# Products that nobody reads ahead of the first exponential, and the rows of images 8 to 15 loaded inside the attention loop

## The chip, the cores and the metric

The kernel runs on one core of one Trainium2 chip. The metric is the device time of one execution in microseconds (us); lower is better. PE is TensorE, DVE is VectorE, ACT is ScalarE, POOL is GpSimd, and SP is the engine that here only issues transfers.

## What is computed

The input is one x of 16 images with 256 channels. A state-space kernel turns it into tokens h (16 images, 256 tokens, 256 columns). Then one transformer block follows: attention with 16 heads of 16 columns, and a feed-forward part with one shared and 16 routed experts.

```python
h = tok(log_dt, inv_A_real, A_imag, B_ri, x, 256)            # 16 x 256 x 256
n = layernorm(h)
q, k, v = split(n @ W_qkv + b_qkv)                           # 16 heads of 16
h = h + softmax(q @ k.T / 4) @ v @ W_out + b_out
n = layernorm(h)
h = h + n + mlp(n, shared) + top2_of_16_experts(n, router)   # capacity 1.25
```

## The kernel before

Three blocks follow each other on all engines: `make_tokens`, `attend` and `experts`. Each ends with a barrier for all engines. The change touches `attend` alone.

`attend` works image by image. For image n, PE transposes the normalised rows (`x_transposed`, into bank X), ACT and DVE split the result into a high and a low part (`x_hi`, `x_lo`), and PE multiplies with the weights (`q_or_k`, 12 products of 256 columns each for q and for k, and `values`, 12 for v). Each such product is a weight load of 128 columns and a matmul. ACT and DVE split q and k again (`q_or_k_hi`, `q_or_k_lo`, tile `raw`). Then 12 transfers of 128 KB (`stack_half`, three for q and three for k, in two halves s=0 and s=1) restack them into `split`, from SBUF to SBUF.

Scores are computed twice for each pair of heads. The first pass (L1078) only gives each row's maximum, which DVE reduces (`maxima`, L916), POOL splits (`split_max`), PE transposes (`max_transposed`), ACT copies (`max_copy`), and SP writes into `split` by two small transfers (`max_rows`). The second pass (L1082) gives scores less maximum to ACT's exponential (L849). The first pass runs AHEAD = 10 pairs before the second. An image has NP = 8 pairs. So ten pairs of first-pass scores stand before the first exponential: all eight of image 0 and two of image 1. In this text they are pairs 0 to 9. First-pass scores of one pair are four products into two banks; PE may write a bank again when DVE has reduced it.

What stands ahead of the loop over images (`for c in LOOPS`) is written out by hand on each engine and is called the prologue here: on PE the lines from `x_transposed(0)` to `pairs(6, AHEAD)`, three images' q, k and v and the ten pairs. In the prologue bank POB takes q, Y takes k and S2B takes v. Bank S2B + 1 is not used until the first exponential's scores.

SP issues its transfers in program order on one queue. First come the rows h of image 0, of images 1 to 3 and of 4 to 7, then six small transfers of constants, then `stack(0, 0)` and `stack(0, 1)`. Then `load` brings the rows of images 8 to 11 and 12 to 15, each as two transfers of 512 KB (line 610), then `stack(1, 0)`, `stack(1, 1)`, `max_rows(0, 0)` and `stack(2, 0)`. ACT issues three transfers itself: the q half s=0 of image 0. In the loop, round c issues `max_rows(c, 1)`, `stack(c + 2, 1)`, `max_rows(c + 1, 0)`, the store of y for image c - 2, and `stack(c + 3, 0)`, each behind its wait.

Who needs the rows of image 8 and later: DVE's `row_stats(c + 5)` at the last pair of round c, with a wait for `h_loaded` at image 8 (round 3) and at image 12 (round 7).

POOL's order in round 0 is: normalise image 4 (it needs the transposes of image 3, which PE issues after the first pair of the round), add the bias, build the router's constants (`router.constants`), then `split_max(1, 0)`, for which PE waits in the round's fourth pair (i = 3).

The waits that order the first pass against DVE, and what each pair waits for:

```python
if one: need(pe, s1_max, 2 * p1 + k - 1)
if two: need(pe, p_ready, 2 * p2 + k - 1)
if j1 % 4 in (0, 2): pe.wait_ge(stk[n1 % 2][s1], stacked(n1))
if i % 4 == 0: pe.wait_ge(mrow[c % 2][i // 4], 32 * (c // 2 + 1))
```

Of the kernel before, what the change touches and what calls it, by code (L numbers as in the profile page):

```python
# [360 lines left out]
class AttentionWeights:  # L361
# [30 lines left out]
    def load(self, sp):  # L392
        W_qkv, b_qkv, W_out, b_out = self.dram
        D = self.D

        def wl(dst, src, slow=False):
            sp.dma_start(dst, src, allow_slow_non_contiguous=slow).then_inc(self.loaded, 16)

        wl(self.qkv_raw, W_qkv.rearrange("(t p) n -> p t n", p=P))
        wl(self.wo_raw, W_out.rearrange("(t p) n -> p t n", p=P))  # L400
        for w in range(2):
            wl(self.bq_rows[2 * w:2 * w + 2].rearrange("s (h k) -> s h k", h=2),
               b_qkv[D * w:D * w + D].rearrange("(h s k) -> s h k", h=2, s=2))
        wl(self.bv[:], b_qkv[2 * D:3 * D].rearrange("(t p) -> p t", p=P), slow=True)
        wl(self.bo_rows, b_out.partition_broadcast(P))
# [53 lines left out]
def attend(nc, h_dram, weights, ident, bank_all, psum, h_tok, y_t, y_dram, wide_r, raw, router, shared_w):  # L459
# [6 lines left out]
    S, C, D = h_dram.shape  # L466
# [9 lines left out]
    S2B, POB, X, Y, Z, S1B = 0, 2, 3, 4, 5, 6  # L476
    TT, TS, STT = nc.vector.tensor_tensor, nc.vector.tensor_scalar, nc.vector.scalar_tensor_tensor
    mm = nc.tensor.matmul
# [11 lines left out]
    def real(n):  # L490
        return 0 <= n < C

    def need(eng, done, n):
        if n > 0:
            eng.wait_ge(done, n)

    def where(p):

        g = p // 2
        return g % 2, 4 * (g // 2) + 2 * (p % 2)  # L500

    with ExitStack() as ctx:
# [6 lines left out]
        def sems(name, n):  # L509
            return [sem(f"{name}{i}") for i in range(n)]  # L510
# [6 lines left out]
        def qs(n):  # L517
            return stack_of(n, 0)

        def ks(n):  # L520
            return stack_of(n, 1)

        def qk(n, which, part):
# [4 lines left out]
        pr, wqk, wv, wo, bq, bias_rows = (weights.pr, weights.wqk, weights.wv, weights.wo, weights.bq,  # L528
                                          weights.bias_rows)
# [20 lines left out]
        h_loaded = sems("h_loaded", 4)  # L550
# [37 lines left out]
        def stacked(n):  # L588

            return 96 * (n // 2 + 1)  # L590

        def stack_half(eng, n, s, which):

            t = (qs, ks)[which](n)
            for slot, part in enumerate(((0, 0, 1), (0, 1, 0))[which]):
                r0 = 64 * s + 16 * slot
                eng.dma_start(t[r0:r0 + 16].bitcast(F32),
                              qk(n, which, part)[:, s * S:(s + 1) * S].bitcast(F32)).then_inc(stk[n % 2][s], 16)
# [3 lines left out]
        @block.sync  # L602
        def _(sp):
            h_v = h_dram.rearrange("(t p) c d -> p t c d", p=P)
            n = C // 4

            def load(c0, c1, done):

                for t in range(QT):
                    sp.dma_start(h_tok[:, QT * c0:QT * c1].rearrange("p (c t) d -> p t c d", t=QT)[:, t],  # L610
                                 h_v[:, t, c0:c1]).then_inc(done, 16)

            def stack(n, s):

                if s == 0:
                    for done in (q_hi, q_lo, k_hi, k_lo):
                        sp.wait_ge(done, 2 * n + 2)
                need(sp, s2_ps, 2 * (NP * (n - NB) + (6, 8)[s]))
                if (n, s) != (0, 0):
                    stack_half(sp, n, s, 0)  # L620
                stack_half(sp, n, s, 1)

            def max_rows(n, f):

                sp.wait_ge(m_copied, 2 * n + f + 1)
                for s in range(2):
                    sp.dma_start(qs(n)[64 * s + K1:64 * s + K2, 4 * f:4 * f + 4].bitcast(F32),
                                 mp[8 * s:8 * s + 8, f].bitcast(F32)).then_inc(mrow[n % 2][f], 16)

            load(0, 1, h_first)  # L630
            load(1, n, h_loaded[0])
            load(n, 2 * n, h_loaded[1])
            sp.wait_ge(pool_const, 3)
            for b in range(NB):
                for s in range(2):
                    sp.dma_start(ks(b)[64 * s + K1:64 * s + K2].rearrange("p h (a s) -> p (h a) s", s=64).bitcast(F32),
                                 minus[:].unsqueeze(1).to_broadcast([2, NP * S // 64, 64])).then_inc(k_ones, 16)
            stack(0, 0)
            stack(0, 1)
            load(2 * n, 3 * n, h_loaded[2])  # L640
            load(3 * n, C, h_loaded[3])
            stack(1, 0)
            stack(1, 1)
            max_rows(0, 0)
            stack(2, 0)

            for c in LOOPS:
                if real(c):
                    max_rows(c, 1)
                if real(c + 2):  # L650
                    stack(c + 2, 1)
                if real(c + 1):
                    max_rows(c + 1, 0)
                u = c - 2
                if real(u):
                    sp.wait_ge(y_ready, u + 1)
                    sp.dma_start(y_dram[bass.ts(u, S), :].rearrange("(t p) d -> p t d", p=P),
                                 y[:]).then_inc(router.y_stored, 16)
                if real(c + 3):
                    stack(c + 3, 0)  # L660
                if c == C - 1:
                    sp.wait_ge(stk[0][0], stacked(C - 2))
                    sp.wait_ge(stk[0][1], stacked(C - 2))
                    shared_w.load(sp, E, 0, sw_loaded)
            sp.wait_ge(router.y_stored, 16 * C)
# [371 lines left out]
        def _(pe):  # L1037
# [16 lines left out]
            def scores(c, i):  # L1054

                p1, p2 = NP * c + i + AHEAD, NP * c + i
                n1, j1 = p1 // NP, p1 % NP
                s1, h1 = where(j1)
                s2, h2 = where(i)
                one, two = real(n1), real(c)  # L1060
                if one:
                    if j1 % 4 in (0, 2):
                        pe.wait_ge(stk[n1 % 2][s1], stacked(n1))
                if two:
                    if p2 == 0:
                        pe.wait_ge(k_ones, 16 * 2 * NB)
                        pe.wait_ge(v_ready, EARLY)
                    if i % 4 == 0:
                        pe.wait_ge(mrow[c % 2][i // 4], 32 * (c // 2 + 1))
                for k in range(2):  # L1070
                    if one:
                        need(pe, s1_max, 2 * p1 + k - 1)
                    if two:
                        need(pe, p_ready, 2 * p2 + k - 1)
                    for q in range(QT):
                        if one:
                            r = slice(64 * s1, 64 * s1 + K1)
                            last1 = mm(psum[S1B + k][:, q * S:(q + 1) * S], qs(n1)[r, h1 + k, q * P:(q + 1) * P],  # L1078
                                       ks(n1)[r, h1 + k], start=True, stop=True)
                        if two:  # L1080
                            r = slice(64 * s2, 64 * s2 + K2)
                            last2 = mm(psum[S2B + k][:, q * S:(q + 1) * S], ks(c)[r, h2 + k, q * P:(q + 1) * P],  # L1082
                                       qs(c)[r, h2 + k], start=True, stop=True)
                    if one:
                        last1.then_inc(s1_ps, 1)
                    if two:
                        last2.then_inc(s2_ps, 1)
# [42 lines left out]
            def x_transposed(n):  # L1130
                pe.wait_ge(xn_ready, n + 1)
                need(pe, xt_lo, n)
                need(pe, v_ready, n if n > EARLY else 0)
                four(X, xn).then_inc(xt_ps, 1)

            def first_q(n):
                pe.wait_ge(xt_hi, n + 1)
                pe.wait_ge(xt_lo, n + 1)
                need(pe, q_lo, 2 * n)
                q_or_k(n, 0, q_ps)  # L1140

            def first_k(n):
                need(pe, k_lo, 2 * n)
                q_or_k(n, 1, k_ps)

            def first_v(n):
                need(pe, v_ready, n)
                values(n)

            def pairs(first, end):  # L1150
                for p in range(first, end):
                    scores(*divmod(p - AHEAD, NP))

            x_transposed(0)
            first_q(0)
            first_k(0)
            x_transposed(1)
            first_v(0)
            first_q(1)
            first_k(1)  # L1160
            pairs(0, 2)
            first_v(1)
            x_transposed(2)
# [8 lines left out]
            for c in LOOPS:  # L1172
                a, d, t, u = c + 3, c + 1, c - 1, c - 2
# [890 lines left out]
```

## Time and profile before

| what | us |
|---|---|
| median of three runs | 923.39 |
| lowest and highest run | 922.7 and 933.41 |
| the profiled execution, device time | 929.31 |
| its span, first to last instruction | 927.6 |
| mean granted TensorE clock in it | 0.914 |

The granted clock is given as a share of full speed: 1.00 is 2.4 GHz and 0.50 is 1.2 GHz. Starts in the rows are microseconds from the start of the span. "Idle before" in brackets is how long that engine had waited and what ended the wait. A busy time of matmuls is modelled up to the end of the last one; so rows of PE that follow without a gap may overlap by some tenths.

### The profile page before, as it was taken

To read this page: it belongs to the slowest core of one execution; us is meant where nothing else is said; L and a number is where in the kernel's file an instruction comes from. 1 tells how busy PE (TensorE), PEld (TensorE's weight loads), DVE (VectorE), ACT (ScalarE), POOL (GpSimd) and SP (SyncE) were. 2 spreads that over 40 slices of the span, in tenths; PEclk is the share of its full clock that TensorE was granted. 3 is DMA by queue.
4 is the path that set the end of the run, shared out by engine and by line. 5 is a ranking of instruction groups with operands and counts; after the bars stand their busy time and mean duration, and the time that the engine had idled before them with its cause. 6 is when DMAs were issued, how large, how long until landed. Compare 5 with 4: busy or idle time off the path is not lost. (4 is left out here: it accounts for less than half of the span.)

```text
span 927.6 us, 19439 instructions
## 1 busy us (share of the span) xinstructions
PE 803.4 (87%) x7195; PEld 695.9 (75%) x7195; DVE 642.5 (69%) x1310; ACT 451.2 (49%) x941; POOL 518.1 (56%) x700
## 2 busy tenths in 40 slices
PE   3245448999999999999897699999999999999977
PEld 3245447767777677777665578999999999999767
DVE  6999545688888988888744586664654645643697
ACT  4111121476766666666553223555655655554321
POOL 1999132335454446664575844346656656633795
PEclk9566675699999999999988799999999999999999
DMA  9532369675666566555220301343354444411565
GB/s 318 199 69 48 70 140 180 80 98 83 99 105 100 82 100 88 83 83 82 49 72 12 105 1 58 104 147 126 127 168 133 129 161 132 150 65 52 171 200 197
DMA packets 94820, 103.53 MB, mean 112 GB/s; under 512 B 26280, under 2 KB 81160, under 8 KB 94728
## 3 DMA queue, kind: packets, MB, share of 16 engines
q1 hardware_dynamic: 86616, 80.92, 39.4%
q0 software_dynamic: 7680, 20.98, 7.0%
q8 instruction: 58, 0.95, 0.5%
q10 hardware_dynamic: 432, 0.39, 0.2%
q14 instruction: 34, 0.28, 0.1%
HBM read 45.02 MB, written 31.46 MB: 82 GB/s over the span
## 5 line engine op out<-in xcount | busy, mean ns | idle before, releaser
L1670 PE MATMUL bank<-xt,split 128*128 128x320 f32 (+5 forms) x1476 | 251.1, 327 | 14.4 <-DVE hf L1889 8.1
L1670 PEld LDWEIGHTS bank<-xt,split 128*128 128x128 f32 (+1 forms) x1476 | 224.9, 182 | 29.7 <-DVE hf L1889 9.8
L916 DVE TENSOR_REDUCE mx<-bank 128x2 f32<-128x512 f32 x256 | 164.6, 685 | 43.6 <-PE bank L1078 43.2
L1889 DVE TENSOR_TENSOR hf<-bank,sg 128x320 f32<-128x320 f32 (+5 forms) x123 | 63.6, 517 | 142.9 <-ACT sg L1789 140.8
L849 ACT ACTIVATE pr<-bank 128x512 f32<-128x512 f32 x256 | 139.7, 598 | 42.2 <-PE bank L1082 41.1
L1939 POOL DMA_INDIRECT pair_rows_scratch<-yb,pair_of x80 | 78.4, 980 | 93.7 <-ACT yb L1768 74.5
L1701 PE MATMUL bank<-split,hid 128*128 128x256 f32 (+1 forms) x1008 | 126.1, 284 | 0.7 <-DVE h_tok L1923 0.7
L1701 PEld LDWEIGHTS bank<-split,hid 128*128 128x128 f32 (+1 forms) x1008 | 122.9, 191 | 1.5 <-issue 0.9
L1932 POOL DMA_INDIRECT xg<-y_scratch,row_of x80 | 92.1, 1151 | 54.4 <-issue 23.5
L1789 ACT ACTIVATE sg<-bank 128x320 f32<-128x320 f32 (+5 forms) x123 | 56.7, 461 | 129.2 <-PE bank L1670 126.3
L1078 PE MATMUL bank<-split 48*128 48x256 f32 x512 | 105.0, 322 | 14.9 <-DVE mx L916 9.7
L1078 PEld LDWEIGHTS bank<-split 48*128 48x128 f32 x512 | 74.2, 196 | 42.7 <-issue 17.5
L1082 PE MATMUL bank<-split 50*128 50x256 f32 x512 | 103.4, 318 | 1.6 <-ACT pr L849 1.6
L352 PE MATMUL bank<-w_pow,g_all 64*64 64x64 f32 x1024 | 39.4, 344 | 50.3 <-DVEq L278 50.3
L352 PEld LDWEIGHTS bank<-w_pow,g_all 64*64 64x64 f32 x1024 | 38.4, 247 | 51.4 <-issue 51.4
L1082 PEld LDWEIGHTS bank<-split 50*128 50x128 f32 x512 | 72.7, 193 | 4.6 <-ACT pr L849 3.4
L1744 ACT ACTIVATE hid<-hf 128x320 fp32r<-128x320 f32 (+5 forms) x123 | 60.1, 488 | 28.0 <-DVE hf L1889 28.0
L686 POOL TENSOR_TENSOR vare<-mv,eps 128x2 f32<-128x2 f32 x32 | 6.3, 197 | 118.5 <-DVE mv L883 118.5
L1098 PE MATMUL bank<-pr,va 128*32 128x256 f32 x1024 | 71.6, 399 | 0.1
L1823 DVE TENSOR_TENSOR hid<-hf,hid 128x320 fp32r<-128x320 f32 (+5 forms) x123 | 65.4, 532 | 3.0 <-ACT hid L1744 0.3
L1043 PE MATMUL bank<-xt,wqk 128*128 128x256 f32 x360 | 55.5, 309 | 2.8 <-DVE xt L900 2.1
L1043 PEld LDWEIGHTS bank<-xt,wqk 128*128 128x128 f32 x360 | 49.7, 210 | 7.3 <-issue 2.8
(215 smaller groups left out, 1351.0 us busy)
## 6 DMA issues: line engine op xcount, KB each, us to landing
split<-raw SPq DMA_DIRECT2D x189, 128.0 KB, 4.8
pair_rows_scratch<-zero SPq DMA_DIRECT2D x4, 2048.0 KB, 15.4
raw<-pair_rows_scratch SPq DMA_DIRECT2D x32, 256.0 KB, 3.0
raw<-in_L_ffn_w_gate_dram SPq DMA_DIRECT2D x16, 352.0 KB, 3.7
raw<-in_L_ffn_w_up_dram SPq DMA_DIRECT2D x16, 352.0 KB, 4.3
h_scratch<-h_out SPq DMA_DIRECT2D x32, 128.0 KB, 2.8
y_scratch<-y SPq DMA_DIRECT2D x16, 256.0 KB, 2.7
raw<-in_L_ffn_w_down_dram SPq DMA_DIRECT2D x16, 256.0 KB, 4.8
```

The source lines that it names most:

```text
L352: last = nc.tensor.matmul(psum[2 * b + s][64 * j:64 * j + 64, q * LB:(q + 1) * LB], g_all[h, r, :, :, g * GP + 2 * q + j].rearrange("p c a ...
L849: A_(pr[:, 2 * (i % 4) + k].rearrange("p t s -> p (t s)"), psum[S2B + k], ACT.Exp, scale=SCALE).then_inc(p_ready, 1)
L916: nc.vector.tensor_reduce(mx[:, :, 2 * j + k], psum[S1B + k].rearrange("p (t s) -> p t s", t=QT), AX.X, ALU.max).then_inc(s1_max, 1)
L1043: last = mm(out, l, r, start=(k == 0), stop=(k == len(pairs) - 1))
L1078: last1 = mm(psum[S1B + k][:, q * S:(q + 1) * S], qs(n1)[r, h1 + k, q * P:(q + 1) * P], ks(n1)[r, h1 + k], start=True, stop=True)
L1082: last2 = mm(psum[S2B + k][:, q * S:(q + 1) * S], ks(c)[r, h2 + k, q * P:(q + 1) * P], qs(c)[r, h2 + k], start=True, stop=True)
L1098: last = mm(psum[POB][32 * j:32 * j + 32, (g % 2) * S:(g % 2 + 1) * S], va[:, n % NV, kt, 17 * h:17 * h + 32], pr[:, h % 8, kt], start=(kt ...
L1670: last = mm(psum[bank + q % 2][0:FW[f], 0:cw], gu[:, l, dt, g, f * P:f * P + FW[f]], x_view(i, r)[:, dt, c0:c0 + cw], start=(m == 0), stop ...
L1701: last = mm(psum[DB + q % 2][:, (s % 2) * D:(s % 2 + 1) * D], hid[0:FW[f], i % 2, l, f, s * P:(s + 1) * P], dn[0:FW[f], r, f], start=(m == ...
L1823: TT(hid[0:FW[f], i % 2, 1, f, c0:c0 + cw], hf[0:FW[f], q % 2, 0:cw], hid[0:FW[f], i % 2, 0, f, c0:c0 + cw].bitcast(F32), ALU.subtract).th ...
L1932: G.indirect_dma_start(xg[:, n % 2, s], None, y_dram, bass.IndirectOffsetOnAxis(ap=row_of[:, NS * n + s:NS * n + s + 1], axis=0)).then_inc ...
L1939: G.indirect_dma_start(y2_dram, bass.IndirectOffsetOnAxis(ap=pair_of[:, NS * n + s:NS * n + s + 1], axis=0), yb[:, s], None).then_inc(sent ...
```

## The change

A helper `busy(n)` issues n products of 512 columns, each with its weight load, into bank S2B + 1, from `wqk` and `wv`. They wait for nothing, and nobody reads their output. 19 of them stand at PE's start of `attend`, 8 after the transposes of image 0, 8 after v of image 0, 10 after k of image 1, and 3 ahead of each of the ten pairs: 75 in all. On SP's queue the two `load` calls for images 8 to 11 and 12 to 15 move from between `stack(0, 1)` and `stack(1, 0)` to the top of rounds 1 and 4.

```diff
             stack(0, 0)
             stack(0, 1)
-            load(2 * n, 3 * n, h_loaded[2])
-            load(3 * n, C, h_loaded[3])
             stack(1, 0)
             stack(1, 1)
             max_rows(0, 0)
             stack(2, 0)
 
             for c in LOOPS:
+                if c in (1, 4):
+                    load((2 + c // 4) * n, (3 + c // 4) * n, h_loaded[2 + c // 4])
                 if real(c):
                     max_rows(c, 1)
...
             def pairs(first, end):
                 for p in range(first, end):
+                    busy(3)
                     scores(*divmod(p - AHEAD, NP))
 
+            def busy(n):
+
+                for _ in range(n):
+                    mm(psum[S2B + 1], wqk[:, 0, 0, 0].rearrange("p r h -> p (r h)"),
+                       wv[:, 0].rearrange("p t n -> p (t n)"), start=True, stop=True)
+
+            busy(19)
             x_transposed(0)
+            busy(8)
             first_q(0)
             first_k(0)
             x_transposed(1)
             first_v(0)
+            busy(8)
             first_q(1)
             first_k(1)
+            busy(10)
             pairs(0, 2)
             first_v(1)
             x_transposed(2)
```

## Rows read from the trace of the kernel before

**Rows 1.** The page: busy time of PE, and the granted clock in 40 slices.

```profile
PE 803.4 (87%) x7195; PEld 695.9 (75%) x7195; DVE 642.5 (69%) x1310; ACT 451.2 (49%) x941; POOL 518.1 (56%) x700
...
PEclk9566675699999999999988799999999999999999
```

**Rows 2.** Windows: busy us of each engine (instructions), granted clock, DMA share, GB/s.

```profile
160.00:180.00 20.00, 18.76 (x105) 14.09 (x104) 12.72 (x21) 7.99 (x16) 7.57 (x26) 0.56 0.80 95
...
200.00:220.00 20.00, 20.00 (x212) 15.16 (x212) 17.88 (x40) 14.35 (x29) 10.08 (x20) 1.00 0.68 95
```

**Rows 3.** Timeline of PE, from the start of the attention block to pair 0.

```profile
121.87 1.11 PE L1050 MATMUL bank<-ident,xn 128*128 128x128 f32 x4 [10.84 <-DVE xn L935]
124.48 5.43 PE L1043 MATMUL bank<-xt,wqk 128*128 128x256 f32 x24 [1.50 <-DVE xt L900]
129.74 0.61 PE L1050 MATMUL bank<-ident,xn 128*128 128x128 f32 x4
...
133.44 3.11 PE L1043 MATMUL bank<-ot,wqk 128*128 128x256 f32 x24 [1.71 <-ACT ot L788]
139.02 0.73 PE L1078 MATMUL bank<-split 48*128 48x256 f32 x4 [2.47 <-DMA split<-raw]
```

**Rows 4.** Windows around two rises of the clock, same columns.

```profile
128.00:130.00 2.00, 2.00 (x13) 2.00 (x12) 1.06 (x3) 0.31 (x2) 1.28 (x1) 0.56 0.00 0
...
522.00:527.00 5.00, 5.00 (x14) 3.98 (x15) 2.92 (x11) 1.84 (x3) 5.00 (x9) 0.63 1.03 338
```

**Rows 5.** Chain of waits that ended last: twelve products of 512 columns, in the experts' block.

```profile
552.95 2.83 PE bank L1670 x12
```

**Rows 6.** Timeline of DVE and ACT, between the transposes of images 0 and 1 and q.

```profile
126.50 1.68 DVE L935 TENSOR_SCALAR xn<-h_tok,mv,rstd 128x256 f32<-128x256 f32 x2 [1.15 <-POOL rstd L687]
...
128.29 0.87 DVE L906 SCALAR_TENSOR_TENSOR raw<-bank,bq,raw 128x256 fp32r<-128x256 f32 x2
...
132.02 0.60 ACT L788 ACTIVATE ot<-bank 128x512 fp32r<-128x512 f32 x1 [1.23 <-issue]
```

**Rows 7.** Timeline of SP's queue and ACT's: issues of transfers.

```profile
116.21 2.91 SPq L610 DMA_DIRECT2D h_tok<-h_scratch  x6
...
130.01 0.66 ACTq L597 DMA_DIRECT2D split<-raw  x1
...
138.10 3.59 SPq L610 DMA_DIRECT2D h_tok<-h_scratch  x4
```

**Rows 8.** Windows of 1 us: the last two columns are DMA share and GB/s.

```profile
145.00:146.00 1.00, 0.89 (x4) 0.50 (x3) 0.00 (x0) 0.74 (x2) 0.00 (x0) 0.50 1.07 330
...
162.00:163.00 1.00, 0.64 (x3) 0.50 (x2) 0.99 (x2) 0.00 (x0) 0.00 (x0) 0.50 1.11 125
...
169.00:170.00 1.00, 1.00 (x6) 0.67 (x6) 0.49 (x1) 0.58 (x2) 0.10 (x1) 0.50 0.25 34
```

**Rows 9.** Timeline of PE and DVE, from pair 2 to pair 8.

```profile
145.50 1.22 PE L1078 MATMUL bank<-split 48*128 48x256 f32 x4
...
151.73 2.51 PE L1043 MATMUL bank<-xt,wqk 128*128 128x256 f32 x12
...
155.95 1.97 DVE L916 TENSOR_REDUCE mx<-bank 128x2 f32<-128x512 f32 x3
...
162.44 1.39 PE L1078 MATMUL bank<-split 48*128 48x256 f32 x4 [0.36 <-DVE mx L916]
...
163.28 1.29 DVE L916 TENSOR_REDUCE mx<-bank 128x2 f32<-128x512 f32 x2 [0.29 <-PE bank L1078]
```

**Rows 10.** Timeline from the first exponential to PE's transposes in the fourth pair of round 0.

```profile
168.24 1.13 ACT L849 ACTIVATE pr<-bank 128x512 f32<-128x512 f32 x2 [6.67 <-PE bank L1082]
...
169.90 1.04 POOL L701 TENSOR_TENSOR xn<-h_tok,mv 128x512 f32<-128x512 f32 x1 [3.57 <-PE bank L1050]
...
175.87 0.36 POOL L716 TENSOR_TENSOR ms<-mx,ms 128x8 fp32r<-128x8 f32 x2
178.03 0.39 PE L1121 MATMUL bank<-ident,ms 128*16 128x128 f32 x2
```

## The prediction

> **What bounds the kernel now.** I read the page first. PE is busy 87% of the span, and its clock row stands at 9 nearly everywhere but in slices 2 to 8, which are 23 to 185 us [rows 1]. Everything the change touches lies in there, so I asked for windows. From 160 to 180 us PE was busy 18.76 of 20 us at a mean clock of 0.56; from 200 to 220 it was busy 20.00 of 20 at 1.00 [rows 2]. So PE sets the time once the loop runs, and a microsecond saved ahead of it should reach the end. What sets the time in the prologue is not one engine. The timeline shows PE waiting 10.84 us for the first normalised rows, 1.50 and 1.71 us for the parts of xt, and 2.47 us for the first stacked tile; between the waits it runs mostly at 1.2 GHz (granted clock 0.50) [rows 3, 8]. The DMA columns show the third party: from about 132 us to 169 us, in each window of 1 us that I asked for, the share is about 1.1, that is full, and only after 169 us does it fall to 0.25 [rows 8]. There are two rates in it: 330 GB/s and more between 145 and 151 us, and 125 GB/s around it. The first is the load of rows (issued from 138.10 on [rows 7], served in its turn), four transfers of 512 KB (2.1 MB; at 0.330 MB/us it would be 6.4 us, and the stretch lasts 6.1); the second are the stacks, 0.131 MB by 0.125 MB/us, 1.05 us each.
>
> **The price of a product, at either clock.** Twelve products of 512 columns at the full clock took 2.83 us, 0.236 us each [rows 5]. 24 of 256 columns took 3.11 us at the full clock (0.13 each) and 5.43 us at half (0.226 each) [rows 3]; a product of 512 columns at half clock is not in a clean row, so it is twice 0.218, the second figure without its last drain: 0.44 us. As bounds I keep 0.24 and 0.45.
> The Trainium skill, page "TensorE: Matmul & The Clock Gate", section "Back-to-back issue gap", gives some 131 ns for a product of 512 columns in a stream of load and matmul. By that rule the 13 products in a row below would cost 1.7 us and not 3.1, and the start of pair 0 would be left to the transfer; the trace says 236, and it decides. The same page, section "PE-mode transpose", says the full clock does not engage for transposes. By that, every step with transposes would stay at 1.1 us, and the sum below would be 0.5 us smaller. The trace has four transposes in 1.11 us at half clock and in 0.61 us at full clock [rows 3], so I take them as halved.
>
> **The 19 at the start.** The block begins at about 116.2 us, where SP issues its first transfer [rows 7], and the rows are ready at 121.8 [rows 3], so there are 5.6 us of idle time to fill. How soon does the clock rise? Under the 24 products from 124.48 it rose at some 129.8 (0.56 in the window 128 to 130), after 5.3 us. In the experts' block it rose within 522 to 527: mean 0.63, so for the last 1.3 us, after 3.7 us [rows 4]. With 3.7 to 5.3 us at 0.44 each, 8.5 to 12 products are slow, and the other 10.5 to 7 take 0.236 each: the group lasts 6.2 to 7.0 us and ends at 122.4 to 123.2. That is 0.5 to 1.3 us late; I take 0.9. If the clock never rises it is 8.4 us, 2.7 late.
>
> **From there to pair 2: I expect nothing.** The transposes now take 0.6 instead of 1.1 and end at 123.4 (before 122.98). The 8 products (1.9 us) hold PE until 125.3, while xt's parts are ready at 124.8; q and k then take 3.1 us instead of 5.4 and end at 128.4 instead of 129.9. But the transfers of image 0 don't wait for PE's k alone. DVE does `normal(1)` (126.50, for 1.68 us) before q's low part (128.29, ready at 129.16) [rows 6], and that chain starts at `x_lo(0)`, which comes 0.4 later. So q's low part is ready at 129.6, and ACT's first issue comes at 129.7 instead of 130.01 [rows 7]: 0.3 us earlier. From then the queue is full with twelve stacks (12.6 us) until the load began at 145 [rows 8]. Pair 2 needs the half s=1, the last of the twelve, so it starts at 145.2 instead of 145.50 [rows 9]. What PE gains in between (pair 1, v of image 1, transposes) ends in this wait. Pair 0 is even some 0.3 late: ACT issues its three transfers before `x_hi(1)` at 132.02 [rows 6], so q and k of image 1 start at 133.1 as before within 0.3, end at 136.2, and 13 products (3.1 us) lead to 139.3 against 139.02. If the first groups are on time the gain here is up to 1 us; if they are late, minus 1.
>
> **From pair 2 to the first exponential: 6.0 us.** Now PE and DVE alternate, and before they did so mostly at half clock (0.50 at 145 and at 162) [rows 8]. DVE reduces a pair in 1.29 us and waits 0.3 each time for PE, so pairs follow each other in 1.6 us [rows 9]. At full clock a pair costs PE 3 x 0.236 + 4 x 0.13 = 1.2 us, so DVE is the bound, and a pair takes 1.3 to 1.4.
> - Pairs 2 and 3: 145.2 to 147.1. q of image 2, 12 x 0.13 = 1.6: 148.7. The two transposes of the maxima wait for DVE's last maximum and POOL's 0.8: 149.5. k: 1.6, to 151.0, against 154.24 before (151.73 + 2.51) [rows 9]. Gained: 3.2.
> - DVE starts the maxima of pair 4 at 1.7 us after k, as before (154.24 to 155.95) [rows 9], because it first makes q's and k's low parts: 152.7. Two pairs at 1.3, PE done with pair 5 at 154.3. v: 1.6, to 155.9. Before, the pair at 162.44 is pair 7, so pair 6 started 1.6 earlier, at 160.9 [rows 9]. Gained: 5.0.
> - Three products, pair 6, and DVE's first maximum at 157.1. Four pairs; PE is let go for the first exponential's scores after the first maximum of pair 9, 7 x 0.65 + 0.2 = 4.7 us later: 161.8. Exponential at 162.2 instead of 168.24 [rows 10]. Gained: 6.0.
>
> Is the DMA queue ready by then? The scores of the first exponential need `stack(1, 1)` and, behind it on the queue, `max_rows(0, 0)`. Today `stack(1, ...)` waits 6.1 us for the load. Without the load its twelve transfers run from 145 to 157.6 and the two small ones land by some 159, 3 us before 161.8. With the load still there, this would be 165. So the second part of the change is worth 3 of the 6 us, and without the first part it would be worth nothing: PE itself only arrives 0.8 us ahead of 168.24 [rows 10].
>
> **Round 0: 2.5 us more.** The clock stayed at half until some 177.5 us, since from 160 to 180 the mean is 0.56: 2.4 us at 1.00 [rows 2]. At full clock PE would reach the transposes of the fourth pair in about 5.6 us instead of 10.6. POOL stands in the way: it starts at 169.90, when the transposes of image 3 are done, and has the maxima split at 176.23 [rows 10], 6.3 us later. After the change it starts at 161.8 + 0.5 + 0.6 + 0.15 = 163.05 and is done at 169.4; PE's transposes run at 169.5 instead of 178.03. So 8.5 us are gained in all, and from there both kernels run at full clock.
>
> **The load in the loop.** Rounds 1 and 4 get 1 MB each, 3.1 us of the queue. The queue is 0.68 busy there [rows 2], and the rows are needed two and three rounds later, at about 20 us a round. Behind the load on SP stands `max_rows(c, 1)`, which waits for ACT anyway, and for which PE waits in the fifth pair of the round. It follows `stack(c + 2, 0)`, whose six transfers end at about the time when the round starts. Price: 0, at most 3 us each.
>
> **Sum.** The profiled execution of 929.31 us (span 927.6) less 8.5 is 920.8. That execution is 5.9 us above the median of the runs shown. Against the median: 923.39 - 8.5 = 914.9.
>
> **Rivals.**
> - *The queue or ACT takes the place of PE, and little is left.* If the stacks of images 0 and 1 start later, or small transfers take long to land, the first exponential is set by `max_rows(0, 0)`, and the overshoot of the first groups (0.9 and 0.3 us) is all that is added. For it: the queue is full for 37 us. Against: 3 us of slack by my count. It gives 2 to 4 us: 920.4. Chance 0.17.
> - *The clock doesn't hold: slower.* A pair then costs PE 3 x 0.44 + 4 x 0.22 = 2.2 us against 1.6 now: +5.5 for ten pairs. The 19 add 2.7; the two groups of 8 take 3.5 where PE waited 1.5 and 1.7, +3.8; the 10 take 4.4 against 2.5, +1.9. Together 13.9: 937.3. It decides when the clock is at half as the pairs start; the products cost more than they give as soon as three of them exceed DVE's 0.3 us of idle and the work of PE isn't faster. For it: from 168 to 177 PE was busy nearly without a gap and was still granted half [rows 2]. Against: it rose twice under dense products. Chance 0.08.
> - *The late load makes PE wait.* Two times up to 3 us in rounds 1 and 4, seen as idle time before L1078 by DMA. It gives a gain of 3 to 5: 919.4. Chance 0.07.
> - *More comes back*, if the first group ends on time and the whole chain of image 0 moves ahead: 11 to 14 us, 911. Chance 0.08.
>
> The forecast, a gain of 6 to 11, has 0.60. The likeliest is 914.9. A measurement of this kernel tells about 2% from no change, which is 18.5 us; no case reaches it by its sum. The range is 908.5 to 921.5, which leaves out the slower case and a little of the others. Faster by over 2%: 0.03; within 2%: 0.94; slower: 0.03.
>
> **What would show it.** Right: clock 1.00 from about 121 us through the first exponential and on; that exponential near 162; the DMA share falling below 1 near 164; pair 0 and pair 2 within 0.5 us of where they were; PE waiting about 2 us for POOL in the fourth pair of round 0; no idle time of PE by DMA in rounds 1 and 4. Wrong: slices at half clock among the ten pairs, the first exponential released by the queue, or pair 2 shifted by over 1.5 us.

## The result, and the profile after

The change is faster by a little less than forecast: 922.76 us (median of 20 runs) against 927.84 us for the kernel before in the same comparison, ratio 0.9929 with a 95% interval of 0.9906 to 0.9952. The median given before the prediction, 923.39 us, was that of three runs and came out 4.4 us below that of twenty; on its scale the ratio makes 916.8 us (914.7 to 919.0). Forecast were 914.9 and a gain of 8.5 us; measured by the ratio are 6.6 us, with an interval of 4.4 to 8.7. The plain quotient of the two medians is 0.9945, a gain of 5.1 us, within that interval. The change stays within 2%. The ratios in this document leave out runs over 1.5% above the fastest of their kernel: a few of the kernel before, and one of 2548.5 us of the variant e8 below, of which nothing more is known.

The profiled execution took 927.43 us, with a span of 925.7. It is the slowest of the change's 20 runs, so it shows less of the gain than most. In it, the attention block began 1.42 us later than in the profile before (SP's first issue at 117.63 instead of 116.21 [rows 7]), in a part that the change doesn't touch. From here on, "block time" is a time less that first issue.

The first view is the timeline of the changed kernel, PE and the first transfers of ACT and SP. L1158 are the products that nobody reads.

```profile
117.63 2.91 SPq L610 DMA_DIRECT2D h_tok<-h_scratch  x6
...
117.66 6.20 PE L1158 MATMUL bank<-wv,wqk 128*128 128x512 f32 x19 [5.22 <-PEq L67]
123.70 0.60 PE L1050 MATMUL bank<-ident,xn 128*128 128x128 f32 x4
...
130.37 1.96 ACTq L597 DMA_DIRECT2D split<-raw  x3
...
139.81 0.73 PE L1078 MATMUL bank<-split 48*128 48x256 f32 x4
...
146.17 0.74 PE L1078 MATMUL bank<-split 48*128 48x256 f32 x4 [1.22 <-DMA split<-raw]
...
148.50 2.93 PE L1043 MATMUL bank<-xt,wqk 128*128 128x256 f32 x12
...
159.75 0.98 PE L1158 MATMUL bank<-wv,wqk 128*128 128x512 f32 x3
160.65 0.81 PE L1078 MATMUL bank<-split 48*128 48x256 f32 x4
```

Up to the first exponential the landmarks in block time are these. The forecast ones are the prediction's less 116.2.

| landmark | before | forecast | change |
|---|---|---|---|
| transposes of image 0 begin | 5.7 [rows 3] | 6.2 to 7.0 | 6.1 |
| ACT's first stack | 13.8 [rows 7] | 13.5 | 12.7 |
| pair 0 | 22.8 [rows 3] | 23.1 | 22.2 |
| pair 2 | 29.3 [rows 9] | 29.0 | 28.5 |
| first exponential | 52.0 [rows 10] | 46.0 | 48.3 |
| transposes of maxima, fourth pair of round 0 | 61.8 [rows 10] | 53.3 | 58.4 |

Up to pair 2 nothing is gained but 0.8 us, where 0.3 were forecast. Between pair 2 and the first exponential 5.7 us were forecast and 3.0 came. In round 0, forecast with 2.5, nothing came. Two views say why. The first is DVE's and ACT's timeline, the second the windows of the clock.

```profile
159.62 1.29 DVE L916 TENSOR_REDUCE mx<-bank 128x2 f32<-128x512 f32 x2 [1.04 <-PE bank L1078]
161.19 1.29 DVE L916 TENSOR_REDUCE mx<-bank 128x2 f32<-128x512 f32 x2 [0.28 <-PE bank L1078]
162.90 1.29 DVE L916 TENSOR_REDUCE mx<-bank 128x2 f32<-128x512 f32 x2 [0.41 <-PE bank L1078]
...
165.89 1.32 ACT L849 ACTIVATE pr<-bank 128x512 f32<-128x512 f32 x2 [6.80 <-PE bank L1082]
```

```profile
144.00:146.00 2.00, 0.95 (x6) 0.46 (x4) 0.90 (x3) 0.93 (x2) 0.00 (x0) 1.00 1.15 127
146.00:148.00 2.00, 1.83 (x9) 1.29 (x9) 1.29 (x2) 0.00 (x0) 0.00 (x0) 1.00 1.13 126
148.00:150.00 2.00, 2.00 (x11) 1.82 (x11) 1.29 (x2) 0.00 (x0) 0.32 (x2) 0.61 1.13 115
```

```profile
165.00:168.00 3.00, 2.75 (x16) 2.03 (x18) 2.08 (x4) 1.56 (x3) 0.26 (x1) 0.58 0.00 0
168.00:171.00 3.00, 3.00 (x20) 2.13 (x19) 2.65 (x5) 2.49 (x6) 2.84 (x3) 0.50 0.00 0
174.00:177.00 3.00, 3.00 (x32) 1.44 (x29) 2.17 (x5) 1.61 (x5) 0.06 (x1) 0.71 0.77 117
```

First, a pair still takes 1.6 us. DVE starts the maxima of pairs 6, 7 and 8 at 159.62, 161.19 and 162.90 with 0.28 and 0.41 us of waiting for PE ahead of the last two, as it did before [rows 9]. PE is busy all the while: three products take 0.9 us, from 159.75 to 160.65, and they stand between the bank that DVE has freed and the scores that PE writes into it next. Second, the clock stays at 1.00 through most of the prologue, but not in two places. It falls at some 148.4 us, after PE has waited 1.22 us for pair 2's transfer, so q of image 2 takes 2.93 us instead of 1.6. And it falls at about 165.5 us, just as the first exponential's scores begin, and is back only at 175.7. In the kernel before it was back at some 177.5 us, 9.3 us after its first exponential; here it is 9.8 us after. So the first half of round 0 ran at half clock in both.

### The profile page after: what moved, and what is told of

The parts are those of the page before. It is cut to its first block and busy times, and to the rows that moved or that the text cites. A ratio compares the mean times of both kernels' runs of the same rounds, so it can differ in the third digit from the quotient of the medians.

```text
span 925.7 us, 19589 instructions
## 1 busy us (share of the span) xinstructions
PE 812.6 (88%) x7270; PEld 699.5 (76%) x7270; DVE 642.6 (69%) x1310; ACT 450.6 (49%) x941; POOL 518.3 (56%) x700
## 5 line engine op out<-in xcount | busy, mean ns | idle before, releaser
L849 ACT ACTIVATE pr<-bank 128x512 f32<-128x512 f32 x256 | 139.7, 598 | 43.4 <-PE bank L1082 42.0
L1078 PE MATMUL bank<-split 48*128 48x256 f32 x512 | 101.1, 312 | 10.6 <-DVE mx L916 6.1
L1078 PEld LDWEIGHTS bank<-split 48*128 48x128 f32 x512 | 71.0, 188 | 39.4 <-issue 18.9
L1043 PE MATMUL bank<-xt,wqk 128*128 128x256 f32 x360 | 52.3, 297 | 1.3 <-DVE raw L906 0.7
L1043 PEld LDWEIGHTS bank<-xt,wqk 128*128 128x128 f32 x360 | 46.6, 198 | 5.5 <-issue 2.8
```

Of the source, the lines that this page charges most:

```text
L849: A_(pr[:, 2 * (i % 4) + k].rearrange("p t s -> p (t s)"), psum[S2B + k], ACT.Exp, scale=SCALE).then_inc(p_ready, 1)
L1043: last = mm(out, l, r, start=(k == 0), stop=(k == len(pairs) - 1))
```

## The experiments

I read three stretches of every trace: the prologue (SP's first issue in the block to the first exponential, L849), round 0 (to the first exponential of image 1) and round 1 (to that of image 2). The last column is the timed ratio to the kernel before.

| kernel | prologue | round 0 | round 1 | ratio, 95% interval |
|---|---|---|---|---|
| before | 52.0 | 19.0 | 17.9 | |
| before again | 50.6 | 19.1 | 17.9 | 0.9989 (0.9956 to 1.0021) |
| change | 48.3 | 19.4 | 18.5 | 0.9929 (0.9906 to 0.9952) |
| change again | 48.0 | 16.9 | 18.6 | 0.9918 (0.9894 to 0.9941) |
| e1 products only | 49.5 | 17.9 | 17.9 | 0.9983 (0.9949 to 1.0017) |
| e2 late load only | 51.2 | 18.8 | 18.4 | 0.9996 (0.9964 to 1.0027) |
| e3 one per pair | 49.5 | 18.2 | 18.6 | 0.9964 (0.9935 to 0.9992) |
| e4 round 0 filled | 48.1 | 17.8 | 18.6 | 0.9946 (0.9916 to 0.9975) |
| e5 none per pair | 47.1 | 18.3 | 18.5 | 0.9954 (0.9922 to 0.9986) |
| e6 pair products only | 49.0 | 18.2 | 18.5 | 0.9946 (0.9919 to 0.9972) |
| e7 load behind max_rows | 48.1 | 16.9 | 19.3 | 0.9953 (0.9927 to 0.9979) |
| e8 load in rounds 2 and 5 | 48.2 | 19.4 | 17.9 | 0.9977 (0.9939 to 1.0015) |
| e9 two per pair, round 0 | 46.3 | 17.1 | 17.9 | 0.9940 (0.9901 to 0.9980) |
| e10 last pairs free | 47.7 | 21.9 | 17.9 | 0.9983 (0.9955 to 1.0011) |

The ratios don't rank the variants: the intervals are 4 to 7 us wide and most overlap. They rest on 12 runs of most variants, 11 of e8, 7 of e5 and 6 of the change again. The reasons below rest on the stretches, each from a single execution. The prologue of the kernel before differs by 1.4 us between its two executions, so a smaller difference is read as an effect only where a wait or the clock in the trace shows it.

**Each part by itself.** e1 keeps the products and puts the load back:

```diff
+            load(2 * n, 3 * n, h_loaded[2])
+            load(3 * n, C, h_loaded[3])
             stack(1, 0)
...
-                if c in (1, 4):
-                    load((2 + c // 4) * n, (3 + c // 4) * n, h_loaded[2 + c // 4])
```

> The 75 products, with the rows of images 8 to 15 loaded where they were before. I read three stretches of the trace: prologue (SP's first issue in the attention block to the first exponential: before 52.0 us, change 48.3), round 0 (first exponential to that of image 1: 19.0, 19.4) and round 1 (on to image 2: 17.9, 18.5). Theory: the queue was about to take PE's place; with the load back, stack(1, 1) and max_rows(0, 0) land some 6 us later, at 47.5 to 48.5 us of the block, so the prologue is 48.3 to 49.5, 0 to 1.2 above the change, and PE waits for a transfer ahead of the first exponential. Round 1 is 17.9 again. Rival: the moved load is worth the 3 us that the prediction gave it, prologue 51 or more. Second rival: it is worth nothing, 48.3 and no wait by DMA.

e2 is the kernel before with the load moved as in the change.

> The moved load alone, no products. Theory: the load lies off the path in the kernel before, since PE came to the first exponential's scores without waiting for a transfer; prologue 52.0, round 0 19.0, round 1 18.5 by a wait of 0.6 us for max_rows(1, 1) behind the load. In all 0.6 us slower than before. Rival: the six us of queue time were on the path, prologue 50 or less.

The timeline of PE in e1 shows the wait ahead of the first exponential's scores; there is none by DMA in the change.

```profile
164.38 0.38 PE L1078 MATMUL bank<-split 48*128 48x256 f32 x1 [2.34 <-DMA split<-raw]
```

PE was held 2.34 us by the queue, and the prologue is 49.5 us. The fair comparison is with executions of the change's prologue that also had the clock up late (e7 and e4, where the 19 products took over 7 us as in e1): 48.1. So the moved load is worth 1.4 us in the prologue and takes 0.7 back in round 1 (17.9 in e1). The rival of 3 us is out. In e2 the prologue, 51.2, lies between the two executions of the kernel before, so the load moved alone is worth nothing that shows there, and round 1 is 0.5 us longer. The timed ratios of e1 and e2 both have 1 in their intervals: neither part alone is faster clear of noise. That e1 is timed some 5 us above the change is not seen in its three stretches, which add up to 85.3 us, between the change's two executions (86.2 and 83.5).

**The products ahead of the pairs.** e3 has one per pair instead of three, e5 none, and e6 those alone without the 45 in groups:

```diff
             def pairs(first, end):
                 for p in range(first, end):
-                    busy(3)
+                    busy(1)
```

> One product ahead of each pair instead of three. In the change a pair still took 1.6 us, with DVE idle 0.28 us a pair behind PE. Theory: the three products (0.9 us) stand between DVE's release and its next scores and hold DVE up; with one the pair takes 1.3 to 1.4 us, the prologue 46 to 47 us (1.3 to 2.3 below the change), if the clock stays at 1.00. Rival: one is too few, the clock falls to 0.50 in the ten pairs, a pair takes 1.6 again and the prologue is 48.3 to 49.5.

> The change with the 45 products in four groups ahead of the pairs, and none ahead of the pairs. Theory: the four groups alone move only what ends in the wait of pair 2, and without the pair products the clock is 0.50 from pair 2 on for most of the time; prologue 50 to 51 us (change 48.3, and 51.2 with the moved load alone), pair 2 at 28.5 to 29.5 of the block. Rival: the first groups are what counts, since they lift the clock early; prologue 48.3 to 49.

```diff
-            busy(19)
             x_transposed(0)
-            busy(8)
             first_q(0)
...
-            busy(10)
```

> The change with the 30 products ahead of the pairs and without the 45 in groups. Theory: pair 2 starts at 29.0 to 29.3 as in the kernel before, from there it goes as in the change (19.7 us to the first exponential), prologue 48.7 to 49.3, so the 30 bring nearly all of the gain. Rival: without the groups the clock is not up when the pairs start and three slow products a pair cost 0.5 us each; prologue 51 or more.

e5 is the surprise: its prologue is the second shortest of all, 47.1 us, shorter than the change's. Its timeline of DVE, and its windows:

```profile
157.90 3.99 DVE L916 TENSOR_REDUCE mx<-bank 128x2 f32<-128x512 f32 x6 [0.31 <-PE bank L1078]
162.18 1.29 DVE L916 TENSOR_REDUCE mx<-bank 128x2 f32<-128x512 f32 x2 [0.29 <-PE bank L1078]
```

```profile
156.00:159.00 3.00, 2.45 (x18) 2.06 (x17) 2.59 (x7) 0.60 (x1) 0.00 (x0) 1.00 1.10 127
161.00:164.00 3.00, 2.40 (x13) 2.01 (x12) 2.36 (x5) 0.15 (x1) 1.16 (x4) 0.52 0.53 62
164.00:167.00 3.00, 3.00 (x20) 1.80 (x18) 1.98 (x4) 2.42 (x5) 1.41 (x2) 0.50 0.00 0
```

With nothing between them, three pairs take 3.99 us at the full clock, 1.33 each, and the view shows no wait of DVE's among them: that is the figure which the prediction wanted with the products in. The clock rose again there without them, as k of image 2 ran (150.9 us); it fell at 161 us, and the pair at 162.18 has its 0.3 us of idle back. That fall costs e5 in round 0 (18.3, against 16.9 where the clock stays up). My expectation of 50 to 51 was wrong. The rival came nearer, though it too had 48.3 at least. The series of DVE's maxima shows what products ahead of a pair cost while the clock is at 1.00. Both runs are described further down. The first line is e10, where three pairs of four have none (four pairs in 5.28 us); the others are e9 with two (3.04 us from pair 6 to pair 8):

```profile
157.56 5.28 DVE L916 TENSOR_REDUCE mx<-bank 128x2 f32<-128x512 f32 x8 [1.01 <-PE bank L1078]
...
156.58 2.62 DVE L916 TENSOR_REDUCE mx<-bank 128x2 f32<-128x512 f32 x4 [0.78 <-PE bank L1078]
159.62 2.58 DVE L916 TENSOR_REDUCE mx<-bank 128x2 f32<-128x512 f32 x4 [0.42 <-PE bank L1078]
```

That is 1.3 us a pair with none, 1.5 with two and 1.6 with three. In e3 the rival's prologue came, 49.5, and the reason has something of both: pairs 6 and 7 started 1.3 us apart, then the clock fell at about 162 us. Its prologue also carries a late first group (the 19 took 7.1 us), so the 49.5 isn't all due to the one product. e6 came in at 49.0, within the range expected, but not by the way expected. Its pairs 0 and 1 started 2.2 us apart, as their products ran at half clock, and pair 2 came at 30.5 us of the block instead of 29.0 to 29.3. From there it took 18.5 us and not 19.7, since the clock was at 1.00 under q of image 2 and stayed there for all the pairs that followed. In this one execution the 30 alone bring some two thirds to three quarters of the prologue's gain, and not nearly all.

**Round 0.** e4 adds products in round 0:

```diff
                     scores(c, i)
+                    if c == 0 and i < 3:
+                        busy(2, Y)
                     if i == 0:
...
+                        if c == 0:
+                            busy(4, Y)
                         if real(d):
                             max_transposed(d, 0)
```

> The change, plus ten more products nobody reads in round 0 (two after the scores of each of the first three pairs, four ahead of the transposes of maxima in the fourth), into the bank Y that nobody uses there. Theory: round 0 runs at half clock because PE without the products is not dense enough for the chip to grant the full one; with them the clock is 1.00 and round 0 takes 16.3 to 17.3 us against 19.4, 2 to 3 us faster. Rival: the clock holds but POOL's chain or ACT sets the round, 18.5 to 19.4. Second rival: the clock falls all the same and the ten products cost 3 to 4 us more.

> The change once more, beside its variants on one chip. The profile of the change showed only 2.8 us gained within the attention block up to round 2, but the timed runs 6.6. Theory: the clock's falls and rises are at other places in each execution, and the profiled one was an unlucky one: it fell at 31 us of the block and again just after the first exponential. Here round 0 is between 17.8 and 19.4 and the prologue 47.5 to 49.5, ratio 0.990 to 0.997. Rival: the difference of 4 us lies outside the block.

In e4 the clock is 1.00 from 6 us of the block to the end of round 1, and round 0 takes 17.8, outside the ranges of all three theories. In the second execution of the change round 0 takes 16.9 with no product in it, less than the 17.8 to 19.4 that I expected of it; its prologue and its ratio are in the ranges. The windows of that execution, and PE's timeline at the fourth pair:

```profile
162.00:165.00 3.00, 2.51 (x19) 1.73 (x18) 2.75 (x5) 1.08 (x2) 0.37 (x1) 1.00 0.03 3
165.00:168.00 3.00, 2.58 (x22) 1.78 (x23) 2.74 (x6) 2.95 (x7) 2.72 (x3) 1.00 0.00 0
```

```profile
171.59 0.38 PE L1121 MATMUL bank<-ident,ms 128*16 128x128 f32 x2 [0.84 <-POOL ms L716]
```

So the same kernel has two round 0s: 19.4 us where the clock falls at its start (the change, e8) and 16.9 where it stays (change again, e7). e8 and e7 differ from the change only in later transfers. Where it stays, PE waits 0.84 us for POOL, the wait that the prediction put there. So e4 doesn't show that its products held the clock: e7, with the same prologue, kept it without any. It shows their cost, about 1 us against a round in which the clock holds by itself.

**Where the late load goes.** e7 puts it behind `max_rows(c, 1)`, e8 into rounds 2 and 5.

```diff
-                if c in (1, 4):
-                    load((2 + c // 4) * n, (3 + c // 4) * n, h_loaded[2 + c // 4])
+                if c in (2, 5):
+                    load((2 + c // 5) * n, (3 + c // 5) * n, h_loaded[2 + c // 5])
```

> The change with each late load behind max_rows(c, 1) instead of ahead of it. Theory: round 1 took 18.5 us instead of 17.9 because max_rows(1, 1) stood behind the load on the queue, and PE waited 0.64 us at the fifth pair; behind it the wait is gone and round 1 takes 17.9. The other stretches stay. Rival: the load then delays stack(3, 1) or max_rows(2, 0) instead, and round 1 or 2 is 0.5 us or more longer.

> The change with the two late loads one round later each (rounds 2 and 5; the rows are needed in rounds 3 and 7). Theory: it was round 1 alone that had no room for the load, because the restacking of image 3 comes late there; round 1 takes 17.9 us instead of 18.5, round 2 stays at 18.9. Rival: the wait moves along with the load, round 1 17.9 and round 2 19.5.

The first line is the change in round 1, the second is e7 at the first pair of round 2; both are PE's timeline.

```profile
194.15 0.35 PE L1078 MATMUL bank<-split 48*128 48x256 f32 x1 [0.64 <-issue]
```

```profile
199.22 0.38 PE L1078 MATMUL bank<-split 48*128 48x256 f32 x1 [1.34 <-DMA split<-raw]
```

In e7 the wait at the fifth pair of round 1 is gone, and one of 1.34 us for the restacking takes its place: 19.3 us, the rival. In e8 round 1 is back at 17.9 and round 2 is 18.9 as everywhere, so the later place is free within these rounds. That e8 was timed at 0.9977 has another place in its trace, below.

**Two combinations.** e9 has two products a pair but eight ahead of pair 2, and six around the first two pairs of round 0; e10 leaves pairs 7 to 9 without and has e4's ten in round 0. Both have e8's load.

```diff
-                    busy(3)
+                    busy({2: 8}.get(p, 2))
...
+                    if (c, i) == (0, 0):
+                        busy(2, Y)
                     scores(c, i)
+                    if c == 0 and i < 2:
+                        busy(2, Y)
```

> Loads in rounds 2 and 5; two products a pair instead of three, but eight ahead of pair 2, where PE waited 1.3 us for the queue; two ahead of the first exponential's scores and two behind each of the first two pairs' scores of round 0. Theory: two products fit into the time that DVE takes for a pair, so a pair takes 1.3 to 1.4 us and the clock stays at 1.00 throughout; prologue 46.5 to 47.3, round 0 17.0 to 17.6, round 1 17.9, together 81.4 to 82.8 (change 83.5 and 86.2 in two executions). Rival: the clock falls with two as it did with one; prologue 48 or more.

```diff
-                    busy(3)
+                    busy((3, 3, 8, 3, 3, 3, 3, 0, 0, 0)[p])
```

> Loads in rounds 2 and 5; three products a pair for pairs 0 to 6 (eight ahead of pair 2), none for pairs 7 to 9, and the ten products in round 0. Theory: the last three pairs take 1.3 us each instead of 1.6, and the products in round 0 lift or hold the clock; prologue 47.0 to 47.5, round 0 17.8, round 1 17.9. Rival: the clock falls in the last pairs, at about 45 us, and takes until the middle of round 0 to rise; round 0 19 or more.

e9 is the best by its trace: 81.3 us for the three stretches, against 83.5 and 86.2 for the change and 88.9 and 87.5 for the kernel before. Its clock is 1.00 from 3 us of the block through all three stretches. That the expected sum came (to 0.1 us) is not due to the reason given, as a pair still took 1.5 us and not 1.3 to 1.4; what it has against the change is q of image 2 at full clock (1.68 us instead of 2.93), less time per pair, and round 0 at full clock. Its time, 0.9940, can't be told from the change's. e10 shows the price of a product at the wrong moment. Its clock fell at 47.2 us of the block, behind the free pairs and ahead of the first exponential. In the change and e8, which have no free pairs, it fell at 47.8 to 47.9, so the fall need not come from the free pairs. The ten products then ran at half clock, and round 0 is the longest of all, 21.9 us. PE's timeline there (the 1.22 us include the last drain; the next instruction starts after 1.02 us, against 0.58 us behind such a pair in e4):

```profile
163.62 1.22 PE L1158 MATMUL bank<-wv,wqk 128*128 128x512 f32 x2
166.78 1.22 PE L1158 MATMUL bank<-wv,wqk 128*128 128x512 f32 x2
```

**What differs between executions of one kernel.**

> The kernel before once more, for a second profile of it. Theory: its prologue is 51 to 52 us and its round 0 18.5 to 19.5 in each execution, since PE is never dense enough there; what lies behind round 1 differs by some us between executions of one kernel. Rival: it has lucky executions too, with round 0 at 17 us. The ratio holds 1.

The kernel before had 50.6 and 19.1: the theory held but for a few tenths. I also measured from the first copy of y_t (L824, image 0) to the eleventh: 209.8 to 210.0 us in all fourteen traces. So nothing that these kernels change shows there. From the eleventh copy to the end of the block it is 82.2 (e2) to 92.6 us (e8), in no relation to the products. The windows of e8 show a fall of the clock late in the block:

```profile
435.00:440.00 5.00, 4.29 (x36) 2.35 (x35) 4.48 (x14) 2.73 (x6) 0.00 (x0) 0.70 0.31 70
445.00:450.00 5.00, 4.84 (x36) 2.72 (x32) 2.52 (x6) 1.54 (x3) 3.29 (x8) 0.50 0.15 46
```

The same windows of the change's second execution are at 1.00. Over the whole part, from the eleventh copy to the end of the block, the time goes with the mean clock: from 82.2 us at 0.91 to 92.6 us at 0.74, with departures of a microsecond or two from that order among the fourteen traces. The lines are e8, the kernel before and e2; the clock is the third number from the end:

```profile
430.03:522.59 92.56, 78.65 (x590) 56.48 (x590) 51.44 (x127) 40.25 (x83) 48.69 (x85) 0.74 0.18 39
...
433.57:519.54 85.97, 69.36 (x590) 49.89 (x590) 48.58 (x127) 40.24 (x82) 48.63 (x85) 0.86 0.18 42
...
432.07:514.26 82.19, 65.73 (x590) 48.20 (x590) 50.19 (x127) 39.94 (x82) 48.33 (x85) 0.91 0.18 44
```

This part costs e8 6.6 us against the kernel before and 8.1 us against the change's second execution (92.6, 86.0 and 84.4), as much as the whole change brings or more. That is why the profiles of single executions don't rank kernels by their span. The timed runs agree: among the runs of the kernel before beside e8, e9 and e10, the five fastest (921.5 to 922.8 us) were granted 0.920 to 0.926 on average, and the three of 934.4 to 934.7 us 0.903.

## Why the prediction was right, and where it was not

- *The price of a product.* 0.236 us at full clock was right: 13 of them took 3.14 us (3.1 forecast). The figure from the page "TensorE: Matmul & The Clock Gate" of the Trainium skill (section "Back-to-back issue gap"), 131 ns, would have made it 1.7; the trace decides for 3.14. Four transposes took 0.60 us at full clock against 1.11 at half [rows 3], so here transposes do run at the full clock, which that page's section "PE-mode transpose" denies them.
- *The 19 at the start.* The transposes behind them began 5.9 to 7.3 us into the block in the ten traces with the group, forecast 6.2 to 7.0.
- *Nothing before pair 2.* Right within 0.5 us: 0.8 came, 0.3 were forecast. In e7, with a late rise, pair 2 even came at 29.6, where the kernel before had 29.3 and 28.6.
- *From pair 2 to the first exponential, 5.7 us after pair 2's own 0.3: 3.0 came.* This is the step that failed: the term was sized at nearly twice what came, for two reasons. The first is the term "a pair takes 1.3 to 1.4", which counted PE's work, 1.2 us, against DVE's 1.3 as if they ran side by side. But PE issues in order, and its scores of the second bank wait for DVE; the three products come only after that. e5 has 1.33 a pair without them, e9 1.5 on average with two, the change 1.6 with three. The second is the fall of the clock at the queue's wait of pair 2, which cost 1.3 us for q alone; the prediction had itself named half clock among the ten pairs as a sign of being wrong. The clock was at 0.50 from 30.4 to 30.8 us of the block on in the change's two executions, e5 and e8, where it had risen by 3.5 us. Where it had risen only at 5.6 to 6.2 us (e1, e4, e7, e10) it did not fall there and q took 1.68. e9 had risen at 3.0, had eight products ahead of pair 2, and did not fall. So filling that wait helped in the one execution that can show it; when the clock rises counts too, and why is open.
- *The queue is ready in time.* Right, and with more in hand than 3 us: e1 has 6.1 us of load more and waits 2.34, so without the load the queue is some 3.8 us ahead of PE. With the load, the queue was reckoned at 165 us, 48.8 of the block; e1's scores began at 49.0.
- *Round 0, 2.5 us.* True in half of the executions: 2.2 us against the kernel before in two, and 0.3 us more than before in two. The prediction took the clock for granted once the loop runs ("from there both kernels run at full clock"); the products end at the loop's edge, and there it fell in some executions and not in others. PE waits 0.5 us for DVE at that edge in both kinds, so the wait alone doesn't decide it; what does is not shown. POOL's chain was right, its wait shorter (0.84 us, not 2).
- *The load in the loop, 0, at most 3 us each.* 0.6 us in round 1; round 4 takes 19.8 us in every trace, with the load and without. The rival that had PE wait for it in round 1 was right in kind, though not in size.

So the forecast's gain of 8.5 us is, by the traces, 3.4 us to the first copy of y_t (107.4 and 106.0 us of block time before, 104.6 and 101.9 in the change). The timed ratios say 6.6 and 7.6, the medians of the first comparison 5.1. The profiled execution of the change being its slowest (927.43) may account for some of the gap. The rest stays open: two profiles a side, with late stretches that differ by up to 10 us, can't settle 3 us. That the timed gain came so near to 8.5 us is therefore in part luck, as the terms that were to make it up did not come in their sizes. No sign that the change makes the late fall of the clock rarer is in the traces: that part has a mean clock of 0.86 in both executions of the kernel before, 0.86 and 0.90 in the change's, and 0.74 in e8.

The slower rival (the clock doesn't hold, 13.9 us) did not come, but pair 0 of e6 and round 0 of e10 show its mechanism. Its sum has a slip: ten pairs at 2.2 us against 1.6 are 6.0 us more, not 5.5.

## What to carry to other kernels

In these runs filler on the in-order engine was free only in a wait that ended by something that engine did not feed. In a ping-pong with another engine it stood in the other's way; size it by the other's idle time, and not by the sum of busy times. Try filling the gaps after which the clock falls: here the wait for the queue, and the edge between prologue and loop. e9 has products in both and stayed at 1.00; at the edge that proves little, as the change again and e7 stayed there without. Take several profiles of each variant before you read a microsecond out of them. And a transfer that is off the path still takes queue time from the one behind it: look for the round in which the queue has room.

## What I had not expected of the hardware

The same instructions in the same order took 16.9 or 19.4 us, by whether the clock stayed at 1.00 or fell to 0.50 at their start; nothing between these showed in the four executions with the change's prologue. And falls of the clock late in the block, with nothing of the change near them, moved the time by as much as the change did (6.6 us between e8 and the kernel before, 8.1 between e8 and the change's second execution). The queue's two rates were as read before: under the load in round 1 it moved 349 GB/s (190 to 192 us), and 115 to 127 GB/s in the restacking of the prologue. By an estimate from the first, one 1 MB load cost its successor on the queue some 3 us, of which PE felt 0.64.
